# Sending tokens to experts in three batches, fetching earlier, and hinting the experts' loops

### Which function is being tuned?

```python
x = x + gcn(xn) + performer(xn) @ Wo            # first projection ("proj1")
x = x + attention(layer_norm(x, ln1_w), c_attn_w, c_proj_w)   # second projection ("proj2") ends it
x_ln = layer_norm(x, ln2_w)
logits = x_ln @ w_g.T                           # 1250 x 8
top_vals, top_idx = top_k(logits, 2)
probs = softmax(masked logits)
slot = running count of the tokens of each expert; valid = slot < 312
dispatched[e, slot] = x_ln[token]               # 8 x 312 x 768
h = gelu(dispatched[e] @ c_fc[e])               # 768 -> 3072
out = h @ c_proj_e[e]                           # 3072 -> 768
return x + sum over the token's two experts of prob * out
```

### What was edited?

In the first projection x has four buffers in place of three, the norm's weights are loaded ahead of x, and a tile's fetch is issued before the store of z, behind the store of the tile before. In the second, the norm's weights are loaded ahead of z, TensorE waits for the gate weights only ahead of the first logits, and the routing goes in three batches of tiles (0 to 3, 4 to 6, 7 to 9), all sent from the second projection's phase under a semaphore that outlives it; the experts' phase waits for it ahead of its first load. The experts' loops are made with `hint_back_edge=True`.

```diff
...
 EARLY = 10
-HALVES = [(0, 5), (5, NT)]
+BATCHES = [(0, 4), (4, 7), (7, NT)]
 
...
 
-def experts_phase(p, xn, raw, xbuf, dest, entry, table, out):
+def experts_phase(p, raw, xbuf, dest, entry, table, out, sent):
 
...
         slots, token = f.sb("slots", [CT, E * 3, 2], I32), f.sb("token", [CT, E * 3], I32)
-        scattered, entered, slots_in, token_ready, y_ready = (f.sem(s) for s in ("scattered", "entered", "slots_in", "token_ready", "y_ready"))
+        entered, slots_in, token_ready, y_ready = (f.sem(s) for s in ("entered", "slots_in", "token_ready", "y_ready"))
         x_in, y_out = f.sem("x_in"), f.sem("y_out")
...
 
-            with eng.Fori(0, E - 1) as e:
+            with p.nc.Fori(0, E - 1, engines=bass.OrderedEngineSet([eng.engine]), hint_back_edge=True) as e:
                 body(e, False)
...
         def _(pool):
-            for c in range(2):
-                for t in range(*HALVES[1]):
-                    pool.indirect_dma_start(
-                        xbuf[:, :], bass.IndirectOffsetOnAxis(ap=dest[:, c, t:t + 1], axis=0),
-                        xn[:, t, :], None).then_inc(scattered, 16)
             for c in range(2):
...
                 sp.sem_inc(raw_in[k], 16)
-            sp.wait_ge(scattered, 16 * 2 * (HALVES[1][1] - HALVES[1][0]))
+            sp.wait_ge(sent, 16 * 2 * NT)
             load_x(0)
...
         norm = TileStats(f)
-        x, z, xn = (f.sb(s, [TP, 3, D]) for s in ("x", "z", "xn"))
+        x = f.sb("x", [TP, 4, D])
+        z, xn = (f.sb(s, [TP, 3, D]) for s in ("z", "xn"))
         w = f.sb("w", [TP, D])
         w_in, z_ready, normed, dve_step = f.sem("ln_w_in"), f.sem("z_ready"), f.sem("normed"), f.sem("dve_step")
-        x_in, x_out, z_out = ([f.sem(f"{s}{b}") for b in range(3)] for s in ("x_in", "x_out", "z_out"))
+        x_in, x_out, z_out = ([f.sem(f"{s}{b}") for b in range(4)] for s in ("x_in", "x_out", "z_out"))
         hi_ready = f.sem("hi_ready")
...
             def fetch(t):
-                sp.dma_start(x[:, t % 3, :], x_from[t * TP:(t + 1) * TP, :]).then_inc(x_in[t % 3], 16)
+                sp.dma_start(x[:, t % 4, :], x_from[t * TP:(t + 1) * TP, :]).then_inc(x_in[t % 4], 16)
 
             proj.load(sp)
+            sp.dma_start(w[:], p.d["ln1_w"].partition_broadcast(TP)).then_inc(w_in, 16)
             for t in range(3):
                 fetch(t)
-            sp.dma_start(w[:], p.d["ln1_w"].partition_broadcast(TP)).then_inc(w_in, 16)
             for t in range(NT):
                 proj.ring.await_emptied(sp, 0, 2 * t + 1)
-                sp.dma_start(x_to[t * TP:(t + 1) * TP, :], x[:, t % 3, :]).then_inc(x_out[t % 3], 16)
+                sp.dma_start(x_to[t * TP:(t + 1) * TP, :], x[:, t % 4, :]).then_inc(x_out[t % 4], 16)
+                if t + 3 < NT:
+                    if t:
+
+                        sp.wait_ge(x_out[(t - 1) % 4], 16 * ((t - 1) // 4 + 1))
+                    fetch(t + 3)
                 sp.wait_ge(z_ready, t + 1)
                 sp.dma_start(z_to[t * TP:(t + 1) * TP, :], z[:, t % 3, :]).then_inc(z_out[t % 3], 16)
-                if t + 3 < NT:
-                    sp.wait_ge(x_out[t % 3], 16 * (t // 3 + 1))
-                    fetch(t + 3)
+            for t in range(NT - 4, NT):
+                sp.wait_ge(x_out[t % 4], 16 * (t // 4 + 1))
             for t in range(NT - 3, NT):
-                sp.wait_ge(x_out[t % 3], 16 * (t // 3 + 1))
                 sp.wait_ge(z_out[t % 3], 16 * (t // 3 + 1))
...
             for t in range(NT):
-                b = t % 3
-                dve.wait_ge(x_in[b], 16 * (t // 3 + 1))
-                proj.add(dve, t, x[:, b, :])
-                norm.moments(dve, step, t, x[:, b, :])
+                a, b = t % 4, t % 3
+                dve.wait_ge(x_in[a], 16 * (t // 4 + 1))
+                proj.add(dve, t, x[:, a, :])
+                norm.moments(dve, step, t, x[:, a, :])
                 if t:
...
                     dve.wait_ge(turned.filled, 2 * (t - 3) + 2)
-                dve.tensor_scalar(z[:, b, :], x[:, b, :], norm.mv[:, t, 0:1], norm.scale[:, t, 0:1],
+                dve.tensor_scalar(z[:, b, :], x[:, a, :], norm.mv[:, t, 0:1], norm.scale[:, t, 0:1],
                                   ALU.subtract, ALU.mult).then_inc(z_ready, 1)
...
 
-def projection_route_phase(p, yT, z_from, xn, xbuf, out, dest, entry, moves):
+def projection_route_phase(p, yT, z_from, xn, xbuf, out, dest, entry, sent, moves):
 
...
         slot, valid, row, trash, tmp = col("slot"), col("valid"), col("row"), col("trash"), col("tmp")
-        made, gap_ready, ratio_ready, counted, dest_ready, scattered = (
-            f.sem(s) for s in ("made", "gap_ready", "ratio_ready", "counted", "dest_ready", "scattered"))
-        log = f.ring("log", [6], ["dve"] * 2)
-        sums = f.ring("sums", [7], ["dve"] * 2)
+        made, gap_ready, ratio_ready, counted, dest_ready, wg_in = (
+            f.sem(s) for s in ("made", "gap_ready", "ratio_ready", "counted", "dest_ready", "wg_in"))
+        log = f.ring("log", [6], ["dve"] * len(BATCHES))
+        sums = f.ring("sums", [7], ["dve"] * len(BATCHES))
         block = f.block()
...
             proj.load(sp)
+            sp.dma_start(w[:], p.d["ln2_w"].partition_broadcast(TP)).then_inc(w_in, 16)
             for t in range(3):
                 fetch(t)
-            sp.dma_start(w[:], p.d["ln2_w"].partition_broadcast(TP)).then_inc(w_in, 16)
-            sp.dma_start(wg[:], p.d["gate_w"].rearrange("p (k n) -> p k n", k=KC)).then_inc(w_in, 16)
+            sp.dma_start(wg[:], p.d["gate_w"].rearrange("p (k n) -> p k n", k=KC)).then_inc(wg_in, 16)
             for t in range(NT - 3):
...
                                pattern=[[1, TP]], channel_multiplier=-1).then_inc(made, 1)
+
+            def send(g):
+                for c in range(2):
+                    pool.wait_ge(dest_ready, 2 * g + c + 1)
+                    for t in range(*BATCHES[g]):
+                        pool.indirect_dma_start(
+                            xbuf[:, :], bass.IndirectOffsetOnAxis(ap=dest[:, c, t:t + 1], axis=0),
+                            xn[:, t, :], None).then_inc(sent, 16)
+
             for t in range(NT):
...
                 pool.dma_start(out[t * TP:(t + 1) * TP, :], z[:, t % 3, :], accum_op=ALU.add).then_inc(z_out[t % 3], 16)
-            for c in range(2):
-                pool.wait_ge(dest_ready, c + 1)
-                for t in range(*HALVES[0]):
-                    pool.indirect_dma_start(
-                        xbuf[:, :], bass.IndirectOffsetOnAxis(ap=dest[:, c, t:t + 1], axis=0),
-                        xn[:, t, :], None).then_inc(scattered, 16)
+                if t == 7:
+                    send(0)
+            send(1)
+            send(2)
             for t in range(NT - 3, NT):
                 pool.wait_ge(z_out[t % 3], 16 * (t // 3 + 1))
-            pool.wait_ge(scattered, 16 * 2 * (HALVES[0][1] - HALVES[0][0]))
 
...
             def gate_logits(t):
-                g = t // 5
-                if t == HALVES[g][0]:
+                g = next(g for g, (a, b) in enumerate(BATCHES) if t < b)
+                if t == BATCHES[g][0]:
                     log.acquire(pe, 0, g)
...
                 sums.acquire(pe, 0, g)
-                for t in range(*HALVES[g]):
+                for t in range(*BATCHES[g]):
                     o = sums.bank(g)[0:TP, t * E:(t + 1) * E]
...
 
-            pe.wait_ge(w_in, 32)
-            pe.wait_ge(made, 5)
             for t in range(NT):
...
                     turn(t - 1)
+                if t == 2:
+                    pe.wait_ge(wg_in, 16)
+                    pe.wait_ge(made, 5)
                 if t >= 2:
                     gate_logits(t - 2)
-                if t == 8:
+                if t == 6:
                     slots(0)
+            slots(1)
             gate_logits(NT - 2)
...
             gate_logits(NT - 1)
-            slots(1)
+            slots(2)
 
...
             def ratios(g):
-                a, b = HALVES[g]
+                a, b = BATCHES[g]
                 act.wait_ge(gap_ready, g + 1)
...
                 norm.root(act, t)
-                if t == 7:
+                if t == 6:
                     ratios(0)
+            ratios(1)
             copies(NT - 1)
-            ratios(1)
+            ratios(2)
 
...
             def flat(a, g):
-                return a[:, HALVES[g][0]:HALVES[g][1], :].rearrange("p t e -> p (t e)")
+                return a[:, BATCHES[g][0]:BATCHES[g][1], :].rearrange("p t e -> p (t e)")
 
             def choose(g):
-                a, b = HALVES[g]
+                a, b = BATCHES[g]
                 n = b - a
...
             def place(g):
-                a, b = HALVES[g]
+                a, b = BATCHES[g]
                 dve.wait_ge(ratio_ready, g + 1)
...
             step(dve.tensor_copy(node[:], node_i[:]))
-            dve.wait_ge(w_in, 32)
+            dve.wait_ge(w_in, 16)
             for t in range(NT):
...
                     proj.y_low(dve, t + 3)
```

(14 more changed lines are left out.)

### What does the profiler show before the change?

One profiled execution on the slowest core, in us unless ns is written; L12 is line 12 of the kernel. 1 busy time (PEld: TensorE's weight loads), 2 busy tenths in 40 slices (PEclk: granted clock), 3 DMA queues, 4 the chain that ended last, 5 costly groups with the idle time before them and its releaser, 6 DMA issues. The chain is left out here.

```text
span 4374.9 us, 62151 instructions
## 1 busy us (share of the span) xinstructions
PE 3724.0 (85%) x22671; PEld 3249.2 (74%) x22671; DVE 2170.1 (50%) x4401; ACT 1584.6 (36%) x3156; POOL 329.5 (8%) x235
## 2 busy tenths in 40 slices
PE   5788788799996586988989869999758999999998
PEld 2367677799996355967766756666558999999998
DVE  7799223476665445223343534444444444444553
ACT  8442232366663221123333314434312333333332
POOL 1044000100000200100000000000031000000000
PEclk9989888999998795999999789999778999999999
DMA  3033211222220102110000220000254443454442
GB/s 124 1 134 131 88 56 40 95 73 76 85 75 36 62 6 85 59 47 11 11 11 0 75 84 16 12 12 1 60 149 144 146 159 131 168 162 147 158 153 89
DMA packets 115814, 346.97 MB, mean 79 GB/s; under 512 B 40146, under 2 KB 65515, under 8 KB 99970
## 3 DMA queue, kind: packets, MB, share of 16 engines
q1 hardware_dynamic: 105497, 328.07, 21.4%
q0 software_dynamic: 10080, 15.58, 2.0%
HBM read 276.83 MB, written 70.45 MB: 79 GB/s over the span
## 5 line engine op out<-in xcount | busy, mean ns | idle before, releaser
L149 PE MATMUL psC<-experts_xT_hi,experts_fc_hi 128*128 128x312 f32 x1152 | 357.8, 311 | 25.5 <-DVE experts_xT_lo L2889 14.4
L149 PE MATMUL psC<-experts_xT_lo,experts_fc_hi 128*128 128x312 f32 x1152 | 356.5, 309 | 0.7 <-issue 0.6
L149 PE MATMUL psC<-experts_xT_hi,experts_fc_lo 128*128 128x312 f32 x1152 | 355.9, 309 | 0.0
L2860 DVE TENSOR_TENSOR experts_pr_lo<-experts_raw,experts_pr_hi 128x1536 fp32r<-128x1536 f32 x96 | 168.8, 1758 | 266.6 <-ACT experts_pr_hi L2813 266.6
L2813 ACT CAST experts_pr_hi<-experts_raw 128x1536 fp32r<-128x1536 f32 x96 | 142.0, 1479 | 298.4 <-PE psB L149 298.4
L149 PEld LDWEIGHTS psC<-experts_xT_hi,experts_fc_hi 128*128 128x128 f32 x1152 | 220.1, 191 | 28.7 <-DVE experts_xT_lo L2889 16.1
L2819 ACT ACTIVATE experts_h<-psC 128x312 f32<-128x312 f32 x192 | 82.7, 431 | 405.7 <-PE psC L149 405.6
L149 PEld LDWEIGHTS psC<-experts_xT_hi,experts_fc_lo 128*128 128x128 f32 x1152 | 220.6, 192 | 1.2 <-issue 1.2
L149 PEld LDWEIGHTS psC<-experts_xT_lo,experts_fc_hi 128*128 128x128 f32 x1152 | 219.9, 191 | 0.0
L2860 DVE TENSOR_TENSOR experts_fc_lo<-experts_raw,experts_fc_hi 128x1536 fp32r<-128x1536 f32 x96 | 168.8, 1758 | 46.6 <-ACT experts_fc_hi L2810 43.1
L149 PE MATMUL psA<-gat_e_hi,gat_h_hi 125*128 125x250 f32 x600 | 168.6, 281 | 20.2 <-DVE gat_e_lo L1597 20.2
(11 more groups left out here) (549 smaller groups left out, 10712.0 us busy)
## 6 DMA issues: line engine op xcount, KB each, us to landing
experts_raw<-in_experts SPq DMA_DIRECT2D x96, 1536.0 KB, 6.6
gat_at<-AT_saved SPq DMA_DIRECT2D x20, 610.4 KB
h_hi_saved<-heads_h_hi SPq DMA_DIRECT2D x20, 500.0 KB
h_lo_saved<-heads_h_lo SPq DMA_DIRECT2D x20, 500.0 KB
gat_h_hi<-h_hi_saved SPq DMA_DIRECT2D x16, 625.0 KB
gat_h_lo<-h_lo_saved SPq DMA_DIRECT2D x16, 625.0 KB
x<-in_x SPq DMA_DIRECT2D x20, 375.0 KB
x_saved<-x SPq DMA_DIRECT2D x20, 375.0 KB
```

The costliest lines, as they stand in the source:

```text
L149: mm = pe.matmul(out, a[k][x], b[k][y], start=(first and k == 0 and m == 0), stop=(last and k == n - 1 and m == 2))
L2860: dve.tensor_tensor(out, full, high.bitcast(F32), ALU.subtract).then_inc(ready, 1)
```

### What were the times without the change?

| | us |
|---|---|
| median of three timed runs (4389.7 to 4399.87) | 4395.23 |
| profiled execution, its own time | 4376.67 |
| profiled execution, span of the trace | 4374.9 |
| TensorE busy | 3724.0 (85%) |
| VectorE busy | 2170.1 (50%) |
| ScalarE busy | 1584.6 (36%) |
| GpSimd busy | 329.5 (8%) |

### What was expected?

It took three stretches as the path: first projection (VectorE and its inputs), second projection with routing, and experts (TensorE). Savings of 12 + 14 + 24 + 8 = 58 us gave 4337 us, from 4310 to 4364.

### What happened to the run time?

The edit saved 1.4% of the run time.

The kernel takes 4332.4 us (median of four runs, 4329.06 to 4336.56) against 4393.18 us before (four runs, 4389.7 to 4399.87): 61 us less, a ratio of 0.986 with a 95% interval of 0.9843 to 0.9877. The profiled executions differ by less, 4336.56 against 4376.67 us; the profiled run of before was faster than its other runs.

A forecast was written before the change was run, and what follows sets the result against it.

The forecast's parts named there:

- The early start: Second projection: TensorE idles 22.7 us until the gate weights land; products can begin some 15 us sooner, saving 14 us.
- The hand-over: From last tokens' first addresses to landing: fewer sends left, no change of stage between; some 24 of 40 us saved.
- The first projection: VectorE waits 15.5 us for x and the norm's weights; a fourth buffer and earlier weights save 12 us.
- The loops' hint: Experts' loops: of 11.7 us that TensorE waits only for its loop, the announced branch should save about 8.
- The way to the other side: Early sends meet prefetch and z loads, third batch lengthens routing's tail, hint costs more than it saves: 4402 us.

### Why was the prediction right, and where it was not?

The prediction gave 4337 us, from 4310 to 4364, and the kernel takes 4332.4. The sum of 58 us came close to the 61 measured, but its four terms did not all hold. For 14, 24, 12 and 8 us the pair of traces shows 14.8, 19.4, 1.6 and 2.7: 38.5 in all. Some 10 us came from parts that the sum had no term for, and the pair of traces shows 48 us where the times show 61. That the total came so close is luck.

The main cause of the measured gain is the second projection with its routing and the way to the experts: 44.6 of the 48.1 us that the pair of traces shows. In it TensorE no longer waits 22.7 us for the gate weights, and the last tokens are sent ahead of the change of stage and in a smaller last batch. Taking parts of it back returns the time. With TensorE waiting for the gate weights ahead of its first product the kernel took 4346.4 us, 14.0 more; with the last two of the three batches of tokens sent from the experts' phase 4353.3 us, 20.9 more; with two batches in place of three 4346.3 us, 13.9 more.

- **The early start, 14 us: right.** The prediction read an idle time of 22.7 us and took off what the first z would still hold. With the wait put back the second projection's stretch is 14.8 us longer.

- **The hand-over, 24 us: the mechanism right, the size not.** Expert 0's load was issued 38.7 us behind the last addresses before and 19.3 after; with twelve sends behind the change of stage it was 38.5. So 19.4 us, and it is the place of the sends that counts. The prediction let the load wait for the landing of the last sends, 8 us of issue and about 8 to land behind the last batch's first addresses. The load does wait for that landing, but the last send's issue ends 9.1 us behind those addresses, it lands 10.0 us later, and the load is issued 1.7 us behind the landing: 20.8 us in place of 16. The 1.7 us are a step that the sum lacked: GpSimd's drain at the end of the stage ends 1.28 us behind the last landing in all seven traces with every send ahead of the change of stage, however long the landing took (8.2 to 13.7 us), and only then does the next stage start.

- **The first projection, 12 us: this step failed.** The prediction read VectorE's waits for x and for the norm's weights (15.5 us) as a fetch that is asked for too late, and took away most of them with a fourth buffer. The stretch gave 1.6 us, 111.1 to 109.5; with the old form put back alone it is 110.8, and the kernel's median 5.3 us longer. The waits were the mark of a stream at its full rate: 30 tiles of 125 rows move at about 130 GB/s, and asking sooner only closes the few gaps between them. Issued as 112 and 13 rows, the same bytes reach 234 GB/s and the stretch falls to 90.9 us (the kernel's median by 5.6 us to 4326.9). The view of the DMA engines of the kernel before already had it: 0.3 busy and near 130 GB/s in most slices, while the 128-row weights ran at 344. The Trainium skill, "DMA: Bandwidth & Descriptors", section "Why a DMA increments its semaphore by 16 and not by 1", says that a DMA runs on the largest number of engines up to 16 that divides its slowest dimension: 5 for 125 rows, 16 for 112 and 13 for 13. By that rule, as an estimate, five of sixteen engines would be busy, 0.31, and the trace agrees with its 0.3.

- **The loops' hint, 8 us: over-sized.** TensorE's idle time at the back edges was to shrink from 11.7 to under 4 us; it is 11.5 after. Without the hint alone the kernel took 4336.4 us, 4.0 more but within the spread, and the experts' stretch is 5.4 us shorter with the hint over ten traces. Five of the six back edges still cost 1.75 to 2.13 us each after. The prediction took most of the idle time at a loop's end for something that the hint removes. The traces show what stands in it: at each of these idle times a 16 KB packet on an instruction queue ends 1.6 to 2.0 us before TensorE starts again, with the hint as without, and a longer packet goes with a longer idle time (2.0 us and 2.9 to 3.2). With the hint there are 68 packets on that queue, without it 71 or 72. The Trainium skill, "Runtime: NRT & Kernel Launch", section "Instruction fetch mechanics", says that a taken branch whose target is not in the engine's window must wait for a fetch; the traces agree with their packet at each back edge. Of the 5.4 us some 2.3 are idle time; some 3.3 are busy time, as the granted clock falls to half (1.2 of 2.4 GHz) behind the idle times one to five times with the hint and four or five times without, and 36 products then take 7.0 us in place of 5.4. That the hint spares the clock these falls is not shown: the traces are few, and one with the hint had five.

- **What the sum lacked.** Three batches also took a wait for the logits' bank out of the second projection (4.2 us of TensorE's idle time before, none after; 5.4 us of the stretch come back with two batches). The routing's tail took 2.1 us less, and the load of expert 0 2.2 us less, with two batches too (14.4 us); with the sends in the experts' phase it took 18.6.

- **The way to the other side did not come.** Eight early sends were to collide with the prefetch and the z tiles. The DMA engines' share in the second projection rose from 0.49 to 0.69, and the stretch is still 20.9 us shorter.

Between the 61 us of the times and the 48.1 of the first pair of traces, a second trace of the unchanged kernel gives 55.2. The rest is smaller than the spread of the code ahead of the change: the first projection started between 2457.1 and 2479.5 us in ten traces.

### What carries over to other kernels?

Before taking a wait for a transfer as a fetch issued too late, look at the rate over the whole stretch: if it is flat from end to end, as here, more buffers and earlier issues only moved the wait, and the shape of the transfers was what to change (125 rows as 112 and 13). A stage's last product can be sent before the barrier, under a semaphore that outlives the stage; the barrier then still waited for the landing here, so the fewer sends are left behind the last addresses, the sooner the next stage starts. An idle engine and idle queues between two events don't say that the barrier itself takes the time: set the landing of the last transfer beside it. A weight that is needed two tiles later should have its own semaphore.

### What did the runs show of the hardware that was not expected?

Transfers of 125 rows issued by SyncE ran at about 130 GB/s with the DMA engines 0.3 busy, those of 128 rows at up to 358 GB/s, and 112 plus 13 rows at up to 234 GB/s behind the first loads. Identical code ahead of the change ended between 2457.1 and 2479.5 us in ten traces. GpSimd's drain at the end of a stage ended 1.28 us behind the landing of its last indirect send in seven traces, where that send took 8.2 to 13.7 us to land, and the next phase's first transfer was issued 1.74 us behind the landing. At the back edges of the experts' loops, TensorE started again 1.6 to 2.0 us behind the end of a 16 KB packet on an instruction queue, and behind some of these idle times the granted clock fell to half (1.2 of 2.4 GHz).
